# Causal mask folded into the 128-row float32r products of a hybrid attention block

## The edit

The mask is no longer a product of its own. `g2` and `head_rows` get 128 partitions: rows 64 to 127 of `g2` hold the mask's 64 distinct rows (once, at the start), and rows 64 to 127 of `head_rows` an identity for each half of the 128 output rows, so the product that spreads G for M adds the mask in its contraction. `spread` still reads rows 0 to 47. The bfloat16 tiles and the product that reads them are gone. The wait for the bank is moved ahead of the other waits by a helper, which also makes the filler products of the IDLE table wherever it is called; the entry `("kt", 1): 3` was not used before and is now.

```diff
-        ident_b = sb("ident_b", [P, P], BF16)
-        causal = sb("causal", [P, CT], BF16)
-        head_rows = sb("head_rows", [48, NT, P + DH], F32R)
+        head_rows = sb("head_rows", [P, NT, P + DH], F32R)
...
-        g2 = sb("g2", [48, BT], F32R)
+        g2 = sb("g2", [P, BT], F32R)
...
-        rows_stage, causal_stage = M_flat[0:48, 0:NT * (P + DH)], M_flat[:, NT * (P + DH):NT * (P + DH) + CT]
+        rows_stage, causal_stage = M_flat[:, 0:NT * (P + DH)], M_flat[DH:, NT * (P + DH):NT * (P + DH) + CT]
...
+            def bank_for(use, n):
+                pe.wait_ge(*fill(use, n))
+                keep_busy(use, n)
...
             def turn(use, chunk, done, n):
+                bank_for(use, n)
                 pe.wait_ge(*silu.at(n, done))
-                pe.wait_ge(*fill(use, n))
...
             def spread(name, src, g, n):
-                    pe.wait_ge(*tables_ready.at(0, 3))
-                pe.wait_ge(*fill(use, n))
-                keep_busy(use, n)
+                    pe.wait_ge(*tables_ready.at(0, 2))
+                bank_for(use, n)
...
-                    mm = pe.matmul(psum(use)[:, e * BT:(e + 1) * BT], head_rows[:, 2 * g + e, 0:P], src[:],
+                    mm = pe.matmul(psum(use)[:, e * BT:(e + 1) * BT], head_rows[0:48, 2 * g + e, 0:P], src[0:48],
...
             def add_mask(g, n):
...
+                bank_for(use, n)
                 pe.wait_ge(*g_steps.at(n, 3 + 2 * NJ))
-                pe.wait_ge(*fill(use, n))
                 for e in range(2):
-                    pe.matmul(psum(use)[:, e * BT:(e + 1) * BT], head_rows[:, 2 * g + e, DH:], g2[:],
-                              start=e == 0, stop=False, skip_group_check=True)
-                pe.matmul(psum(use)[:], ident_b[:], causal[:].unsqueeze(1).broadcast_to([P, 512 // CT, CT]),
-                          start=False, stop=True, skip_group_check=True).then_inc(full_sem(use), 1)
+                    mm = pe.matmul(psum(use)[:, e * BT:(e + 1) * BT], head_rows[:, 2 * g + e, DH:], g2[:],
+                                   start=e == 0, stop=e == 1, skip_group_check=True)
+                mm.then_inc(full_sem(use), 1)
...
             def score(name, src, t, n):
-                pe.wait_ge(*fill(use, n))
...
             def s1(t, n):
+                bank_for(("S1", t), n)
                 if t == 0:
                     pe.wait_ge(*silu.at(n, NU))
...
             def a1(t, n):
+                bank_for(("A1", t), n)
                 pe.wait_ge(*drained(("S1", t), n))
...
             def make_tables():
-                dve.tensor_copy(ident_b[:], ident[:]).then_inc(tables_ready.sem, 1)
-                dve.tensor_copy(causal[:], causal_stage).then_inc(tables_ready.sem, 1)
+                dve.tensor_copy(g2[DH:].rearrange("s (c t) -> s c t", c=NC), causal_stage.unsqueeze(1).broadcast_to([DH, NC, CT]))\
+                   .then_inc(tables_ready.sem, 1)
                 dve.tensor_copy(head_rows[:].rearrange("r i d -> r (i d)"), rows_stage).then_inc(tables_ready.sem, 1)
...
-    rows = np.zeros((48, NT, P + DH), np.float32)
+    rows = np.zeros((P, NT, P + DH), np.float32)
...
+    for s in range(DH):
+        rows[DH + s, :, [DH + s, P + s]] = 1.0
```

More of the change, by code:

```diff
@@ L455, in keep_busy, with transposes @@
                     pe.matmul(psum(use)[:, 0:P], ident[:], ident[:], start=True, stop=True)
-            def transposes(use, n, src, ln):
+            def bank_for(use, n):
                 pe.wait_ge(*fill(use, n))
                 keep_busy(use, n)
+            def transposes(use, n, src, ln):
+                bank_for(use, n)
                 pe.wait_ge(*ln_done[ln].at(n, 1))
@@ L515, in decay_columns @@
                     pe.wait_ge(*loaded(w_mid))
-                pe.wait_ge(*fill("gcol", n))
-                keep_busy("gcol", n)
+                bank_for("gcol", n)
                 pe.wait_ge(*g_steps.at(n, 3))
@@ L605, in s2 @@
             def s2(t, n):
+                bank_for(("S2", t), n)
                 pe.wait_ge(*drained(("A1", t), n))
@@ L610, in a2 @@
             def a2(t, n):
+                bank_for(("A2", t), n)
                 pe.wait_ge(*drained(("S2", t), n))
@@ L615, in s3 @@
             def s3(t, n):
+                bank_for(("S3", t), n)
                 pe.wait_ge(*drained(("A2", t), n))
@@ L620, in o @@
             def o(t, n):
+                bank_for(("O", t), n)
                 pe.wait_ge(*drained(("S3", t), n))
@@ L625, in head_means @@
             def head_means(n):
+                bank_for("ms", n)
                 pe.wait_ge(*o_sq.at(n, NC))
-                pe.wait_ge(*fill("ms", n))
                 for i in range(NT):
@@ L654, in ffn_receptance @@
                     pe.wait_ge(*late_ready.at(0, 4))
-                pe.wait_ge(*fill(use, m))
-                keep_busy(use, m)
+                bank_for(use, m)
                 pe.wait_ge(*f_mix[L].at(m, 2))
@@ L1921, in _laid_out @@
         "ident": np.eye(P, dtype=np.float32),
-        "causal": np.where(t >= s, 0.0, -1e30).astype(np.float32),
+        "causal": np.where(t >= s, 0.0, -1e30).astype(np.float32)[DH:],
         "chunk_start": start, "head_rows": rows, "head_cols": cols, "head_mean": mean,
```

## The program it belongs to

```python
def step(carry, inp):
    Hkk, Hkv = carry
    qt, kt, vt, gt = inp
    d = jnp.exp(gt)[..., None, None]
    Hkk = d * Hkk + kt[..., :, None] * kt[..., None, :]
    Hkv = d * Hkv + kt[..., :, None] * vt[..., None, :]
    xq = qt
    for _ in range(N_CHEB):
        xq = qt - CHEB_DAMP * jnp.einsum('bhk,bhkl->bhl', xq, Hkk)
    ot = jnp.einsum('bhk,bhkv->bhv', xq, Hkv)
    return ((Hkk, Hkv), ot)
...
x = x + attention(layernorm(x), ...)
x = x + ffn(layernorm(x), ...)
x = x + ssm(layernorm(x), ...)
x = x + ffn(layernorm(x), ...)
```

## The kernel as it stood

| | before |
|---|---|
| median of 3 runs | 783.58 us (782.65 to 804.04) |
| profiled execution, its own time | 781.48 us |
| its span, slowest core | 779.7 us |
| spans of the cores | 776.3 to 779.7 us |
| granted TensorE clock, mean of each core | 0.964 to 0.971 |
| TensorE busy | 712.0 us, 91% |
| VectorE busy | 589.3 us, 76% |
| ScalarE busy | 450.2 us, 58% |
| GpSimd busy | 380.0 us, 49% |
| DMA in the first two fortieths of the span | 209 and 179 GB/s |

### Its profile

How to read it: one execution, slowest core, us unless ns; L and a number is a source line. 1 busy time by engine, 2 the same in 40 slices (tenths; PEclk the granted TensorE clock), 3 DMA queues, 4 the chain that set the end, 5 groups by cost and what they waited for, 6 DMA issues and landing times.

```text
span 779.7 us, 17955 instructions; the slowest of 8 cores (776.3 to 779.7 us)
## 1 busy us (share of the span) xinstructions
PE 712.0 (91%) x6796; PEld 577.0 (74%) x6796; DVE 589.3 (76%) x1298; ACT 450.2 (58%) x807; POOL 380.0 (49%) x395
## 2 busy tenths in 40 slices
PE   3677979898999999999999999999999998898796
PEld 3535867686788787888678787887888876677685
DVE  3946996697789977997789878997799777465431
ACT  4653564566645884588458763787457833453402
POOL 2157437642685258524764178425853475213111
PEclk9859999998999999999999999999999999999999
DMA  7513212311222103300231122211320123000000
GB/s 209 179 22 80 63 28 55 76 36 28 49 55 55 36 22 80 78 16 22 61 88 23 28 76 67 51 28 32 92 63 8 49 55 82 21 15 1 15 1 13
DMA packets 21588, 40.14 MB, mean 51 GB/s; under 512 B 4688, under 2 KB 9552, under 8 KB 21376
## 3 DMA queue, kind: packets, MB, share of 16 engines
q1 hardware_dynamic: 21504, 39.00, 20.2%
HBM read 8.58 MB, written 2.10 MB: 14 GB/s over the span
## 4 chain that ended last, share of the span: by engine, by line
PE 47%; DVE 26%; issue 8%; POOL 6%; DMA 6%; ACT 3%; SPq 1%; DVEq 1%; POOLq 0%; ACTq 0%
DVE y L1289 9%; PE bank L557 6%; PE bank L575 6%; PE bank L645 6%; DVE Z L1378 5%; PE bank L701 4%; PE bank L588 4%; DMA Z<-Z 3%; POOL Z L1711 3%; PE bank L742 3%; PE bank L489 2%; PE bank L534 2%; PE bank L684 2%; PE bank L660 2%; PE bank L672 2%
## 5 line engine op out<-in xcount | busy, mean ns | idle before, releaser
L1378 DVE TENSOR_TENSOR Z<-bank,M 64x512 f32<-64x512 f32 x192 | 132.2, 688 | 39.8 <-DMA Z<-Z 19.2
L1711 POOL TENSOR_TENSOR Z<-x,expG 128x512 f32<-128x512 f32 x64 | 81.3, 1276 | 80.7 <-DVE x L1387 44.1
L575 PEld LDWEIGHTS bank<-Z,W 128*64 128x64 f32 x2880 | 92.1, 139 | 35.2 <-DVE Z L1378 24.1
L1289 DVE SCALAR_TENSOR_TENSOR y<-bank,w_conv,y 128x256 f32<-128x256 f32 x288 | 116.0, 473 | 2.7 <-ACT y L980 2.7
L575 PE MATMUL bank<-Z,W 128*64 128x64 f32 x2880 | 103.3, 226 | 12.9 <-DVE Z L1378 12.0
L1029 ACT ACTIVATE W<-kv 64x1024 f32<-64x1024 f32 x64 | 67.7, 1058 | 52.0 <-PE bank L575 51.0
L917 ACT ACTIVATE xn<-xres,ln_nb,ln_rs 128x256 f32<-128x256 f32 x64 | 35.1, 598 | 82.7 <-POOL ln_nb L1676 82.6
L557 PE MATMUL bank<-x,kT 128*128 128x256 f32 x256 | 71.0, 401 | 0.9 <-DVE x L1387 0.9
L489 PE MATMUL bank<-xT_hi,w_qkv_lo 128*128 128x260 f32 x192 | 64.7, 337 | 6.4 <-DVE y L1289 4.0
L1711 POOL TENSOR_TENSOR Z<-qT,expG 128x512 f32<-128x512 f32 x32 | 41.4, 1293 | 57.9 <-ACT expG L1053 56.3
L1753 POOL TENSOR_TENSOR Hst<-Hst,expG 128x1024 f32<-128x1024 f32 x28 | 53.6, 1914 | 30.8 <-DMA W<-Hst 30.8
(11 more groups left out here) (169 smaller groups left out, 1662.8 us busy)
## 6 DMA issues: line engine op xcount, KB each, us to landing
W<-Hst SPq DMA_DIRECT2D x60, 256.0 KB, 3.8
Z<-Z SPq DMA_DIRECT2D x96, 128.0 KB, 2.2
xres<-in_x SPq DMA_DIRECT2D x8, 256.0 KB, 4.2
out_x<-xres SPq DMA_DIRECT2D x8, 256.0 KB, 3.2
w_o<-in_w_o SPq DMA_DIRECT2D x1, 1024.0 KB, 8.4
expG<-in_w_qkv SPq DMA_DIRECT2D x3, 256.0 KB, 5.5
oT<-in_w_qkv SPq DMA_DIRECT2D x3, 256.0 KB, 5.9
uT<-in_w_in SPq DMA_DIRECT2D x1, 512.0 KB, 7.9
```

What stands on the lines that cost most here:

```text
L575: mm = pe.matmul(psum(use)[hs, i * CT:(i + 1) * CT], W[:, t % 2, h, i, m * DH:(m + 1) * DH], Z[:, Pi, h, i, :], start=True, stop=True)
L1289: ins = dve.scalar_tensor_tensor(acc, psum(("qkv", c))[:, i + 1:i + 1 + BT], w_conv[:, c, i:i + 1], acc, ALU.mult, ALU.add)
L1378: ins = dve.tensor_tensor(Z[rows, i, h], product(use)[rows], chunk_of(M, t)[rows], ALU.mult)
L1711: return pool.tensor_tensor(Z[:, i, 1], src, expG[:, :, t * CT:(t + 1) * CT], ALU.mult)
```

## On the chip

The kernel now needs 1.4% more time.

| | before | after |
|---|---|---|
| median | 792.14 us (782.65 to 804.04, 4 runs) | 793.55 us (792.56 to 795.68, 4 runs) |
| profiled execution, its own time | 781.48 us | 793.44 us |
| its span, slowest core | 779.7 us | 791.6 us |
| spans of the cores | 776.3 to 779.7 us | 785.0 to 791.6 us |
| granted TensorE clock, mean of each core | 0.964 to 0.971 | 0.927 to 0.936 |

The ratio of after to before is 1.0138, with a 95% interval of 1.0087 to 1.0188: slower by over 1%, though TensorE has less to do. In its instructions, 32 mask products are gone, and each of the 3 fillers stands for two (6796 - 32 + 6 = 6770). The ratio sets two of the four executions of the kernel before, 782.65 and 783.58 us, beside 792.56, 793.44 and 795.68 us of the changed kernel; it leaves out the slower two of the kernel before, 800.71 and 804.04 us, and with them in, the medians of the table are 0.2% apart.

The account below looks back on a forecast made before the run. TensorE was taken to bound the kernel where the masks are made. Of 10.2 us removed, three quarters, 7.7 us, would arrive, about 8 us net of small terms: 783.6 - 8 = 775.5 us, range 770 to 783 us.

Parts of the forecast that it names:

- strongest way to the other side: Bigger table delays all later weights, earlier products shift transfers and VectorE's order, gain lost: near 787 us; no separate chance.
- small terms: Costs of 128-row products, bigger table and fillers, against the bank waits' return: net, they take 7.7 us to about 8 us.
- Removed products: In each of 8 blocks four bfloat16 products with an identity go, each 0.32 us on the chain, 10.2 us altogether.
- Three quarters of it arrive: Behind the masks VectorE bounds the middle of each step, so three quarters of 10.2 us arrive, 7.7 us.
- 128 rows instead of 48: The 64 remaining mask products contract 128 rows instead of 48: a few ns each, under 1 us in all.
- Larger table: At the start the head-row table grows from 48 to 128 partitions, 2.3 us of transfer; 0 to 1 us lost.
- Moved waits and fillers: Three fillers before one block's key transposes cost at most 0.5 us; waiting for the bank first returns 1 us or so.

Follow-up runs that it names:

- waits and filler alone: Kernel before with the bank waits moved ahead and three filler products added, bfloat16 mask products kept: ratio 0.9991, in a repeat 0.9984.
- fold alone: Kernel before with the mask folded into the 128-row products, bank waits unmoved, no added fillers: 774.15 us or 788.29 to 794.96 us; repeat ratio 0.9857.
- changed, idle gap filled: Changed kernel with 16 filler products where TensorE idles 2 us at about 181 us: 780.12 us once, 789.01 to 793.89 us in seven executions.
- changed, mask products kept: Changed kernel with the 32 bfloat16 mask products still made, ahead of the 128-row products that overwrite them: 791.35 to 808.24 us in eight executions.

## Afterwards

### Why the prediction was wrong: the clock stood in no term of it

**Main cause of the measured outcome.** The changed kernel measured 793.55 us, a ratio of 1.0138, where 775.5 us was forecast. The cause is a stretch of about 162.7 us in which the granted clock of TensorE is 0.8125. A core that has it mostly takes about 790 us, a core without it about 770 us. That holds for cores of one and the same execution too: 770.6 us beside 790.6 us on one die. Every execution of the changed kernel in that comparison had at least two pairs of cores in it, and the kernel's time is that of its slowest core. The two executions of the kernel before that it was compared with, 782.65 and 783.58 us, have the time of executions without it. In a later comparison the unchanged program of the changed kernel ran without it in 773.72 and 776.42 us, ratio 0.9894 (0.9827 to 0.9961).

The table has all spans of cores of the kernels on eight cores. A pair of neighbouring cores counts as hit when the mean clock of one is at or below 0.955; undisturbed cores have 0.956 to 0.980. The kernel before is counted in the three later comparisons alone.

| kernel | executions with a hit pair | pairs of cores hit | mean span of cores without, us | median span of hit cores, us |
|---|---|---|---|---|
| before | 24 of 51 | 35 of 204 (17%) | 779.2 | 801.0 |
| waits and filler alone | 12 of 24 | 22 of 96 (23%) | 778.8 | 801.3 |
| fold alone | 11 of 14 | 18 of 56 (32%) | 769.3 | 789.3 |
| changed | 22 of 24 | 50 of 96 (52%) | 769.9 | 790.2 |
| changed, idle gap filled | 8 of 8 | 10 of 32 (31%) | 770.2 | 789.2 |
| changed, mask products kept | 8 of 8 | 15 of 32 (47%) | 772.0 | 789.7 |

At like clock the changed kernel is 9.3 us faster without the stretch (779.2 - 769.9) and about 11 us faster with it (801.0 - 790.2). The stretch costs either kernel 20 us or more, twice the gain. Some executions lose more than one such stretch explains: in 12 of the 129 of this table a core has a mean clock below 0.90, down to 0.80, and the slowest core takes 808 to 873 us. None of these was profiled, so how long the lowered clock lasts there is not known.

**The failed step.** The sum was made from durations at full clock, and the granted clock stood in it nowhere. The profiled execution of the kernel before had all cores between 0.964 and 0.971, but one of its three times was already 804.04 us, 20 us above the other two. It was treated as spread. The clocks of that execution are not on record, but its time is that of the executions with the stretch. With 17% of pairs hit, about half of the executions of the kernel before have it; with 52%, nearly all of the changed kernel's. The range ended at 783 us, below every execution of the changed kernel that has it (787.49 us at the least). The strongest way to the other side was put down to the larger table delaying later weights, which no run shows. The sum itself has two small slips: 783.6 - 8 is 775.6, and its small terms, 0 to 2.5 us of cost against 1 us of gain, sooner lower the 7.7 us than raise it to 8.

**Removed products, forecast as 32 times 0.32 us, 10.2 us: the size is nearly right, and half of it has another cause.** In the chain of waits of an undisturbed core of the changed kernel, the part of a step from the feed-forward products to the output projection reads

```profile
347.82 1.92 PE bank L673 x8
349.75 1.61 PE bank L534 x12
351.36 0.43 PE bank L547 x2
351.79 1.77 PE bank L684 x8
353.55 0.66 PE bank L534 x4
354.22 0.67 PE bank L547 x4
354.89 0.44 PE bank L466 x4
355.32 0.24 PE bank L547 x2
```

From 347.82 us to the output projection at 355.58 us that is 7.76 us. In the kernel before it runs from 355.63 to 364.56 us on the same core:

```profile
355.63 1.92 PE bank L672 x8
...
359.12 0.23 PE bank L547 x2
359.35 0.32 PE bank L549
...
362.06 0.23 PE bank L547 x2
362.29 0.32 PE bank L549
362.61 0.43 PE bank L547 x2
363.05 0.32 PE bank L549
363.37 0.44 PE bank L464 x4
363.81 0.43 PE bank L547 x2
364.23 0.32 PE bank L549
364.56 1.51 PE bank L645 x7
```

That is 8.93 us, so 1.17 us less a step where 1.28 us was forecast. But with the mask products made all the same, ahead of the 128-row pair that overwrites them instead of behind the 48-row pair, the same part takes 8.40 us on that core (347.97 to 356.37 us). So 0.64 us a step is the price of the products themselves, 0.16 us each. The other 0.53 us comes with the products still made. The mask products and pairs of a step take 2.60 us in the kernel before, 2.02 us with the mask product first, and 1.34 us without it. That nearly all of 1.28 us a step went away is therefore in part luck: the forecast had no term for the order. The kept products also came with 128 rows and moved waits, but those cost and return next to nothing (below), so the order is what is left; it was not changed by itself.

**Three quarters of it arrive: more did, and the total is 9.3 us against 8 forecast.** In the last four steps that still start a block the distance between the gate column products of successive steps, added up, is 334.8 us before and 330.7 us after (mean of all eight cores, executions without the stretch). That is 1.0 us a step, nearer nine tenths of the 1.17 us than three quarters. With the mask products kept it is 332.5 us on undisturbed cores, about half of the way; why their spans keep more than half of the gain (7.2 of 9.3 us) is not shown. Four such steps give 4.1 us, and another 4.6 us had come by 265 us of the span, of which three steps' saving is 3.5 us. The other 1 us may go with the half-speed pieces there, which were shorter in the execution after (on core 1 the one near 190 us lasts 6.8 us after and 10.2 us before); that part is argued from the clock's records, not isolated.

**128 rows instead of 48 add under 1 us: held.** The four pairs of a step take 1.34 us of the chain (0.43, 0.67 for two, 0.24), in the kernel before 1.32 us (0.23, 0.23, 0.43, 0.43); the weight load is 190 ns in the median against 184 ns:

```profile
L547 PEld LDWEIGHTS bank<-g,head_rows x64: 186/190/337, 38.6 to 606.1; 128*128 128x128 f32 x64
L547 PE MATMUL bank<-g,head_rows x64: 279/384/582, 38.6 to 606.2; 128*128 128x256 f32 x64
```

The median of one product is 384 ns against 278 ns before, where a few ns were expected. It does not reach the time: the union of all 64 is 16.0 us against 15.9 us on core 4. The duration of one overlapping matmul is a poor price.

**Larger table, 0 to 1 us of loss: none seen.** The cast of the table ends at 37.10 us on core 1, where it ended at 37.15 us before:

```profile
36.14 0.96 DVE L1247 CAST head_rows<-M 128x1536 fp32r<-128x1536 f32 x1
```

```profile
36.20 0.95 DVE L1249 CAST head_rows<-M 48x1536 fp32r<-48x1536 f32 x1
```

**Moved waits and fillers, net half a us: at the edge of what can be told.** Alone they gave ratios of 0.9991 (0.9966 to 1.0016) and 0.9984 (0.997 to 0.9997), and undisturbed cores 0.4 us below those of the kernel before (778.8 against 779.2). Beside the fold they gave no gain: 769.9 us with them, 769.3 us with the fold alone.

**What stays open.** Why the changed kernel meets the stretch more often. Kernels with the 128-row fold, on eight cores, met it in 49 of 54 executions, those with the old mask products and 48-row tables in 36 of 75. The comparisons were on different chips, and pairs hit in each were

| comparison | before | waits alone | fold alone | changed | gap filled | mask products kept |
|---|---|---|---|---|---|---|
| first | 13 of 68 | 17 of 48 | 8 of 24 | 7 of 24 | | |
| second | 14 of 68 | | | 30 of 52 | 10 of 32 | |
| third | 8 of 68 | 5 of 48 | 10 of 32 | | | 15 of 32 |

In each the kernels with the fold are above the kernel before, but one kernel varies more than threefold between comparisons, so 32% with the fold alone and 52% with both is no measure of the moved waits. Filling the idle gap of 2 us ahead of the later onset left 10 of 32, so that gap alone is not the cause. The shorter schedule is neither shown nor excluded: with the mask products kept, 15 of 32 pairs were hit, but that schedule is still 7 us shorter than the kernel before's. Whether it is this, the 128-row products, the table at the start or the places at which the cores' steps fall against one another was not isolated. The kernel on two cores had the stretch in one execution of six, so eight cores of it at work are not a condition; what else ran on the chip is not known.

### What to carry to other kernels

When TensorE bounds a kernel on eight cores, price a saving at like clock and price the clock by itself: here 9 us of work were saved and 20 us of clock were lost in the executions compared. A lone time 20 us above the others is evidence of a second outcome with a chance of its own, and a forecast of a maximum over eight cores has to carry it. Compare the spans of cores beside their mean clocks before explaining a ratio: three comparisons of one and the same program gave 1.0138, 0.9894 and 1.0068. And a total that comes out near the forecast does not prove the terms: with the removed products put back ahead of the others, undisturbed cores took 772.0 us, so most of the gain over 779.2 us stayed.

### What the runs showed of the hardware that was not expected

The granted clock has a third level beside 1.0 and 0.5: 0.8125. Thirteen pairs of cores have it in the traces, on cores of either die. In all of them it was over 160.5 to 162.7 us after its onset, whether that was near 121 us of the span (five pairs, always cores 4 and 5) or at 194 to 200 us (eight pairs), and the same dense work then went on at full clock. This is not a law of its length: two cores had a second piece of 5.8 and 5.7 us at the end of the kernel, and while traced cores with one long piece have mean clocks of 0.926 to 0.943, some cores in untraced executions have 0.80, which points to a lowered clock over most of the span.

It takes two neighbouring cores within 0.3 us of each other, while the other pair of the same die can stay at full clock. In 11 of the 13 pairs at least one core had come back from half speed 3.5 to 5.5 us before; in the other two, both near 121 us, neither had. Pairs are not equal: of 150 hit pairs 103 were on cores 4 to 7.

Four bfloat16 products of 512 columns made ahead of float32r pairs of the same banks cost less on the chain than made behind them (2.02 against 2.60 us a step, the pairs included; the pairs had 128 rows in the first case and 48 in the second).
